# Messages of the second stage: two slots made in every odd slot, every other slot weighed and rounded in one step

### What does this kernel compute?

```python
def _L0_gnn_ref(x, edge_row, edge_col, edge_val, weight_l, bias_l, weight_r, bias_r):
    h = x @ weight_l
    msgs = edge_val[:, None] * h[edge_col]
    agg = jax.ops.segment_sum(msgs, edge_row, num_segments=N)
    out = agg + bias_l
    out = out + x @ weight_r + bias_r
    return out

def _L0_ffn_ref(x, Wr, br, W1, b1, g1, be1, m1, v1, W2, b2, g2, be2, m2, v2, Wo, bo):
    feat = jnp.mean(x, axis=0)
    w = jax.nn.softmax(feat @ Wr + br, axis=-1)
    h = jnp.einsum('bfd,edh->bfeh', x, W1) + b1
    h = jax.nn.relu(_bn(h, g1, be1, m1, v1))
    h = jnp.einsum('bfeh,ehk->bfek', h, W2) + b2
    h = jax.nn.relu(_bn(h, g2, be2, m2, v2))
    y = jnp.einsum('bfeh,ehd->bfed', h, Wo) + bo
    return jnp.einsum('bfed,fe->bfd', y, w)
...
x = x + _L0_gnn_ref(_layernorm(x, axis=-1), src, dst, edge_weight, ...)
x = x + _L0_ffn_ref(_layernorm(x, axis=-1)[None], ...)[0]
```

### What does the change do?

In even slots neither ScalarE nor VectorE makes messages. In an odd slot s both make those of slots s + 1 and s + 2, if there are such. For a slot with an even number, ScalarE writes the weighed and rounded copy from the gathered rows in one step of four activations, leaves the gathered rows as they are, and VectorE computes gathered row times weight minus the rounded copy, in four operations of 128x256. For a slot with an odd number the messages are made as before, in five activations and one VectorE operation of 128x1024. VectorE's lower half of the next group's input now stands before the messages of its slot. At the start, the messages of slots 0 and 1 are made on both engines before slot 0.

```diff
+            def message_slots(s):
+                return [q for q in (s + 1, s + 2) if q < EGROUPS] if s % 2 else []
+
+            def fused(s):
+                return s % 2 == 0
...
             @block.scalar
             def _(act):
-                def weigh(s):
+                def upper_messages(s):
 
                     act.wait_ge(s_got[s % RING0], (s // RING0 + 1) * (16 * U))
-                    for u in range(U):
-                        c = s * U + u
-                        last = nc.scalar.activation(got[:, s % RING0, u, :], got[:, s % RING0, u, :], ACT.Copy,
-                                                    scale=w0_f[:, c:c + 1])
-                    last.then_inc(s_msg, 1)
-
-                def upper_messages(s):
-
-                    act.wait_ge(s_msg, s + 1)
-                    if s >= 2:
-                        act.wait_ge(s_prod, s - 1)
-                    nc.scalar.activation(mhi[:, s % 2, :, :], got[:, s % RING0, :, :], ACT.Copy).then_inc(s_mhi, 1)
+                    if fused(s):
+                        if s >= 2:
+                            act.wait_ge(s_prod, s - 1)
+                        for u in range(U):
+                            c = s * U + u
+                            last = nc.scalar.activation(mhi[:, s % 2, u, :], got[:, s % RING0, u, :], ACT.Copy,
+                                                        scale=w0_f[:, c:c + 1])
+                        last.then_inc(s_mhi, 1)
+                    else:
+                        for u in range(U):
+                            c = s * U + u
+                            last = nc.scalar.activation(got[:, s % RING0, u, :], got[:, s % RING0, u, :], ACT.Copy,
+                                                        scale=w0_f[:, c:c + 1])
+                        last.then_inc(s_msg, 1)
+                        act.wait_ge(s_msg, s // 2 + 1)
+                        if s >= 2:
+                            act.wait_ge(s_prod, s - 1)
+                        nc.scalar.activation(mhi[:, s % 2, :, :], got[:, s % RING0, :, :], ACT.Copy).then_inc(s_mhi, 1)
...
                 for s in range(SLOTS):
                     if s in AT[2]:
                         relus(1, AT[2][s])
                     if s - 1 in USE_AT:
                         read_bank(USE_AT[s - 1])
-                    if s + AHEAD < EGROUPS:
-                        weigh(s + AHEAD)
                     if s in AT[0]:
                         relus(0, AT[0][s])
...
-                    if s + AHEAD < EGROUPS:
-                        upper_messages(s + AHEAD)
+                    for q in message_slots(s):
+                        upper_messages(q)
...
             @block.vector
                 def lower_messages(s):
                     dve.wait_ge(s_mhi, s + 1)
-                    nc.vector.tensor_tensor(mlo[:, s % 2, :, :], got[:, s % RING0, :, :],
-                                            mhi[:, s % 2, :, :].bitcast(F32), ALU.subtract).then_inc(s_mlo, 1)
+                    if fused(s):
+                        for u in range(U):
+                            c = s * U + u
+                            last = nc.vector.scalar_tensor_tensor(mlo[:, s % 2, u, :], got[:, s % RING0, u, :],
+                                                                  w0_f[:, c:c + 1], mhi[:, s % 2, u, :].bitcast(F32),
+                                                                  ALU.mult, ALU.subtract)
+                        last.then_inc(s_mlo, 1)
+                    else:
+                        nc.vector.tensor_tensor(mlo[:, s % 2, :, :], got[:, s % RING0, :, :],
+                                                mhi[:, s % 2, :, :].bitcast(F32), ALU.subtract).then_inc(s_mlo, 1)
...
-                one_hot(0)
-                lower_messages(0)
+                for s in range(AHEAD):
+                    one_hot(s)
+                    lower_messages(s)
                 for s in range(SLOTS):
                     if s in AT[4]:
                         add_out(AT[4][s], s)
...
-                    if s + 1 < EGROUPS:
-                        one_hot(s + 1)
+                    made = message_slots(s)
+                    if made:
+                        one_hot(made[0])
                     if s in AT[2]:
                         lower_half(1, AT[2][s])
...
-                    if s + 1 < EGROUPS:
-                        lower_messages(s + 1)
-                    if s in AT[0]:
-                        lower_half(0, AT[0][s])
                     if s + 1 in FFN:
...
+                    for q in made:
+                        if q != made[0]:
+                            one_hot(q)
+                        lower_messages(q)
+                    if s in AT[0]:
+                        lower_half(0, AT[0][s])
```

More of the change, by code:

```diff
@@ L1438, in _ @@
                 for s in range(AHEAD):
-                    weigh(s)
                     upper_messages(s)
```

### What did one profiled run look like?

How to read it: one execution, slowest core, us unless ns; L and a number is a source line. 1 busy time by engine, 2 the same in 40 slices (tenths; PEclk the granted TensorE clock), 3 DMA queues, 4 the chain that set the end, 5 groups by cost and what they waited for, 6 DMA issues and landing times. The chain is left out here.

```text
span 3011.0 us, 53462 instructions
## 1 busy us (share of the span) xinstructions
PE 2722.4 (90%) x18949; PEld 2486.5 (83%) x18949; DVE 2167.3 (72%) x5008; ACT 1514.8 (50%) x3146; POOL 1943.2 (65%) x1692
## 2 busy tenths in 40 slices
PE   5799925899999999999999994689999999999999
PEld 5789825788888888888888873679999999999998
DVE  8898836577777877777777655677777777777762
ACT  4377636788888888888888651111111111111111
POOL 0455458777787777777777203777777777777750
PEclk9999957899999999999999996799999999999999
DMA  2133354333333233323323104887888778777750
GB/s 73 6 80 76 91 143 140 94 97 99 93 107 109 81 109 107 101 88 108 108 80 109 48 22 145 217 209 202 215 215 209 208 207 210 194 206 208 202 154 15
DMA packets 241570, 390.22 MB, mean 130 GB/s; under 512 B 43258, under 2 KB 114834, under 8 KB 241042
## 3 DMA queue, kind: packets, MB, share of 16 engines
q0 software_dynamic: 163072, 310.24, 39.3%
q1 hardware_dynamic: 77940, 74.90, 7.8%
q10 hardware_dynamic: 288, 1.61, 0.1%
HBM read 343.43 MB, written 43.19 MB: 128 GB/s over the span
## 5 line engine op out<-in xcount | busy, mean ns | idle before, releaser
L1324 POOL DMA_INDIRECT f_got<-h_tab,list_cols x784 | 975.5, 1244 | 292.8 <-issue 222.9
L1994 POOL DMA_INDIRECT n_got<-h_tab,edge_cols x784 | 798.2, 1018 | 262.1 <-issue 235.5
L2046 ACT ACTIVATE n_hrh<-bank 128x512 fp32r<-128x512 f32 (+1 forms) x208 | 119.5, 574 | 923.3 <-PE bank L2116 923.3
L1609 DVE TENSOR_TENSOR f_hlo<-edge_cols,f_hhi 128x1024 fp32r<-128x1024 f32 (+1 forms) x208 | 241.9, 1163 | 296.6 <-ACT f_hhi L1414 296.1
L2095 PE MATMUL bank<-n_got,n_hot_h 128*128 128x256 f32 x1168 | 350.8, 300 | 68.9 <-DMA n_got<-h_tab,edge_cols 42.4
L1384 ACT ACTIVATE f_got<-f_got,list_cols 128x256 f32<-128x256 f32 x784 | 334.0, 497 | 154.1 <-DMA f_got<-h_tab,list_cols 154.1
L1495 PE MATMUL bank<-f_mhi,f_hot 128*128 128x256 f32 x1168 | 316.3, 304 | 87.0 <-DVE f_mlo L1603 87.0
L1409 ACT ACTIVATE edge_cols<-bank,f_shf,f_scl 128x512 f32<-128x512 f32 (+1 forms) x416 | 295.0, 744 | 119.5 <-PE bank L1315 86.0
L2096 PE MATMUL bank<-n_got,n_hot_h 128*128 128x256 f32 x1168 | 337.5, 289 | 0.0
L2097 PE MATMUL bank<-n_got,n_hot_l 128*128 128x256 f32 x1168 | 337.3, 289 | 0.0
L2197 DVE TENSOR_SCALAR n_hot_h<-list_cols,rel_f,edge_cols 128x256 fp32r<-128x256 f32 (+1 forms) x784 | 252.9, 392 | 114.6 <-PE bank L2097 114.5
(11 more groups left out here) (327 smaller groups left out, 7410.2 us busy)
## 6 DMA issues: line engine op xcount, KB each, us to landing
f_got<-h_tab,list_cols POOLq DMA_INDIRECT x784
n_got<-h_tab,edge_cols POOLq DMA_INDIRECT x784, 3.7
h_tab<-acc SPq DMA_DIRECT2D x37, 128.0 KB, 3.4
edge_cols<-in_w SPq DMA_DIRECT2D x16, 256.0 KB, 3.1
xn<-acc_tab SPq DMA_DIRECT2D x8, 512.0 KB, 5.6
n_rows<-acc_tab SPq DMA_DIRECT2D x8, 512.0 KB, 5.7
out_rows<-n_rows SPq DMA_DIRECT2D x8, 512.0 KB, 4.6
acc<-in_x SPq DMA_DIRECT2D x4, 896.0 KB, 7.5
```

The source lines that it names most:

```text
L1324: nc.gpsimd.indirect_dma_start(got[:, s % RING0, u, :], None, h_tab[0], bass.IndirectOffsetOnAxis(gidx0[:, s * U + u:s * U + u + 1], 0), b ...
L1609: nc.vector.tensor_tensor(hlo[l][:, :, 0:w], rl[:, :, 0:w], hhi[l][:, :, 0:w].bitcast(F32), ALU.subtract).then_inc(s_lo[l], 1)
L1994: nc.gpsimd.indirect_dma_start(got[:, s % RING, u, :], None, h_tab[1], bass.IndirectOffsetOnAxis(gidx[:, s * U + u:s * U + u + 1], 0), bou ...
```

### How long did it take before?

| | before |
|---|---|
| median of 3 runs | 3011.81 us (3010.88 to 3015.44) |
| the profiled execution's own time | 3012.85 us |
| its span in the profile | 3011.0 us |
| TensorE, matmuls | 2722.4 us busy, 90% |
| VectorE | 2167.3 us, 72% |
| GpSimd | 1943.2 us, 65% |
| ScalarE | 1514.8 us, 50% |
| granted TensorE clock | 0.953 of full speed |

### Did it help?

Slower: a run takes 1.7% more time than it did.

The changed kernel takes 3061.83 us (median of 8 runs, 3058.17 to 3066.42), the kernel before 3011.87 us in the same session (8 runs). The ratio is 1.0168, with a 95% interval of 1.0155 to 1.0181: about 50 us slower, outside the predicted range and on the other side of it.

The account below looks back on a forecast made before the run. TensorE and GpSimd, nearly level, were taken to bound the stretch from 640 us; TensorE could give back about 40 us, of which 24 were taken: 3011.8 - 24 gives 2988 us, range 2966 to 3010 us.

Parts of the forecast that it names:

- neither ScalarE nor VectorE sets the pace: Where the change acts: ScalarE's removed activation, about 100 us, and VectorE's added operations are worth little by themselves; the order counts.
- the lower halves of the hidden layer would no longer queue behind messages: On VectorE: hidden-layer activations stay in even slots, messages move to odd ones, so some of TensorE's 8.3 us wait goes.
- The four one-step VectorE operations: In even slots' messages, four VectorE operations replace one of 1.22 us; bounded at 1.9 us from a 0.48 us row.
- ScalarE's work: One activation of 1.05 us leaves every even slot's messages, about 100 us of ScalarE's time in all.
- Its wait for gathers: ScalarE's 87.6 us of waiting for gathers: some should go, as buffers are asked for later or freed earlier.
- TensorE's 28.5 us of waiting for lower messages: TensorE's idle time on lower halves of messages from 640 us on; most of the 28.5 us should go.
- GpSimd's wait for free buffers: GpSimd's 62.4 us of waiting for message buffers that VectorE frees, from 640 us on; most should go.
- the forecast's 24 us: Gain taken from the about 40 us TensorE can give back; GpSimd's late gathers keep a part.
- The way to the other side: Two slots' messages on VectorE await a late gather, delaying hidden-layer lower halves; gathers slow 0.1 us per slot: about 3032 us.
- 6.2 us per slot as its own pace: GpSimd's gathers from 640 us on: 6.6 us per slot, 6.2 us its own pace, allowing about 60 us of gain.

### Why was the prediction wrong?

The forecast was 2988 us, faster than before by 24 us; the kernel took 3061.83 us against 3011.87 us, a ratio of 1.0168 (1.0155 to 1.0181).

**The main cause.** The rectified hidden layers pass through one buffer. ScalarE writes the second layer of one expert into it, VectorE takes the lower half out, and only then may ScalarE write the first layer of the next expert. The change put the 0/1 matrices and lower messages of two slots on VectorE between the lower half of the first layer and that of the second. From the first layer's rounding to the buffer's release VectorE then works in one run, in most rounds without a gap, and while ScalarE fills the buffer again, 2.6 us, VectorE has nothing to do. Between 800 and 1600 us such a round took 13.7 us in the mean (12.3 to 16.3), and TensorE's own work for the pair of slots is 12.9 us, so the loop set the pace; before the change a pair took 13.2 us. ScalarE's wait for the lower half went from 27.2 us in 30 places to 217.1 us in 83 places. With a second buffer the changed kernel took 2982.44 us, 79 us less, while the same buffer in the kernel before gave only 11 us. (Both runs left out one expert's lower halves of the weights to make room, with the same number of products.) With nothing but the odd-numbered slot's lower messages moved back into VectorE's gap it took 2992.11 us.

**The step that failed.** Two sentences of the forecast. It said that neither ScalarE nor VectorE sets the pace, so that their extra or saved work is worth little by itself; it gave no reason, and the busy times beside it were 154.93 us of 200 for VectorE and 170.07 for ScalarE. Two engines that are each busy for three quarters of the time can still be the limit together, if each one's idle time is the other's work on one buffer. And it said that the lower halves of the hidden layer would no longer queue behind messages. Those of the second layer do: they come right behind two slots' messages and what follows them. In one pair of slots of the trace ScalarE had rounded the second layer at 1213.02 us, and VectorE came to its lower half at 1214.41 us. TensorE's waits for such halves did not fall from 8.3 us, they rose to 17.2 us, and 27.8 us of waiting for ScalarE to empty its banks came beside them. The forecast never looked at what ScalarE waited for ahead of the first layer, and not at what VectorE did in that time. The work of both engines did count once it lay in the loop: without the one-step messages the new order took 3100.53 us, 39 us more, and VectorE waited 94.4 us for ScalarE's messages; in the old order the one-step messages alone cost 5 us.

**What the forecast had right.** The four one-step VectorE operations were bounded at 1.9 us and took 1.67 us in a row. ScalarE's work fell by 91.9 us, forecast about 100. Its wait for gathers fell from 87.6 to 9.6 us, as its new order allows, and TensorE's 28.5 us of waiting for lower messages went. GpSimd's wait for free buffers, which should have gone for the most part, rose from 62.4 to 132.1 us. The loop explains only a part of that: with the second buffer it was still 80.1 us, more than before, so this term was wrong on its own account. There is a benefit behind the loop, but these runs do not confirm the forecast's 24 us: with one operation moved back the kernel is 24 us below before (2992.11 against 3015.8 us in that session), in an order that is no longer the forecast's, and with the second buffer in both kernels the new order is about 20 us faster (2982.44 against 3002.64 us).

**The way to the other side** was half seen. The forecast named two slots' messages in a row on VectorE that hold back the hidden layer's lower halves, but made a late gather the reason and put the time at 3032 us. The gathers were early, not late. The run of messages delays the lower halves without any gather being late, and the kernel is 50 us slower.

The Trainium skill, "Perfetto Trace Analysis", section "Optimization Strategy", says that a gap that comes back again and again on an engine that should be saturated can mean that buffers are too few for the next tile. The trace agrees, though the gap stood on engines that nobody would have called saturated: ScalarE waited 83 times, 2.6 us each (217.1 / 83), and a second buffer took that wait away.

What stays open: how the 50 us divide between the order and the longer VectorE operations. Those are 0.45 us per pair, 44 us over 98 pairs if a loop that sets the pace carries them in full, which is an estimate and close to the loss; no run has the new order with short operations on VectorE and ScalarE's work unchanged. What is shown is that in the old order, together with ScalarE's saving, they cost 5 us, and that opening the loop of the new order gives back more than the loss with these operations in place (79 and 70 us). Open too is why TensorE's mean busy time per product rose from 160.0 to 162.7 ns between 800 and 1600 us (772.30 us for 4828, 752.79 us for 4626); with the second buffer it is 159.2 ns, and TensorE, busy for 792.54 of 800 us, is the limit there.

### What carries over to other kernels?

Before moving work from one place of an engine's order to another, follow every buffer with a single copy through all engines that write and read it, and add up the loop. Compare the sum with the busiest engine's work in the same round: here 13.7 us against 12.9 us, though each engine of the loop was busy for only three quarters of the time. A move out of an idle stretch and into such a loop costs up to its full length. The operation moved back here took 1.13 us in one round of the trace (from its start at 1210.39 us to the next one's at 1211.52 us), about 111 us over 98 pairs, and was worth 70 us, probably because TensorE became the limit on the way (busy for 783.73 of 800 us). The size of a wait on the buffer says little about its price: the wait was 27.2 us in the kernel before, where a second buffer gave 11 us, and 129.0 us with the one-step messages in the old order, at a loss of 5 us. What tells is whether the engine at the other end of the loop has idle time left in the round.

### What did the runs show of the hardware?

GpSimd's pace is not a constant of the kernel. The forecast took 6.2 us per slot as its own pace, from gathers of 1259 ns in the mean between 640 and 1760 us; they took 1192 ns after the change and 1177 ns in the faster run of the changed kernel with a second buffer. Single gathers of the kernel after last from 1.01 us to 3.56 us between 640 and 1760 us. GpSimd, after:

```profile
1208.95 3.54 POOL L1331 DMA_INDIRECT f_got<-h_tab,list_cols  x1 [0.30 <-issue]
1212.80 1.01 POOL L1331 DMA_INDIRECT f_got<-h_tab,list_cols  x1 [0.31 <-issue]
```

The long one ran while VectorE wrote the 0/1 matrix and lower messages of 128x1024 elements one after the other (1209.25 to 1211.61 us). Over the stretch from 640 to 1700 us of the kernel before, the 382 gathers under 1.05 us lay beside VectorE's operations on 128x1024 elements for 29% of their time, the 139 gathers over 1.5 us for 70%; in the kernel after it is 33% and 55%. GpSimd's spans are rough, and no run changed VectorE's operations alone, so a link between the two is not shown.
